# A four-layer graph network on one core: source buckets with a fixed number of tiles, and the low targets of the last layer by counts times resident rows

### What is the reference?

```python
dst = jnp.minimum((6250 * jax.random.uniform(key3, (100000,)) ** 2.0).astype(jnp.int32), 99999)
# src: uniform over 0 .. 6249; both lists are then put in the order of dst

def _L1_gnn_ref(x, edge_index, edge_type, weight, bias):      # "RGCN"
    row, col = (edge_index[0], edge_index[1])
    xt = jnp.einsum('ni,rio->rno', x, weight)
    messages = xt[edge_type, col]
    out = jax.ops.segment_sum(messages, row, num_segments=num_nodes)
    return jax.nn.relu(out + bias)

def _L3_gnn_ref(x, edge_index, W, b):                         # "GCN"
    w = dinv_sqrt[row] * dinv_sqrt[col]
    h = jax.ops.segment_sum(w[:, None] * x[col], row, num_segments=N)
    h = h @ W + b
    return jnp.where(h >= 0, h, LEAKY_ALPHA * h)

edge_index = jnp.stack([src, dst])
h = jnp.maximum(_layernorm(x, axis=-1), 0.0)
x = x + _L0_gnn_ref(h, edge_attr_3, src, dst, ...)
h = jnp.maximum(_layernorm(x, axis=-1), 0.0)
x = x + _L1_gnn_ref(h, edge_index, edge_type_8, ...)
h = jnp.maximum(_layernorm(x, axis=-1), 0.0)
x = x + _L2_gnn_ref(h, edge_index, ...)                       # attention, sums by dst
h = jnp.maximum(_layernorm(x, axis=-1), 0.0)
x = x + _L3_gnn_ref(h, edge_index, L3_gnn_W, L3_gnn_b)
```

### What does the change do?

The source list is loaded as columns of 128 consecutive edges (three loads with rows of 128 words, then transposes on TensorE), so that within a bucket the edges stand in their original order, which is that of `dst`. A source bucket gets a fixed number of tiles: 17 each for the RGCN pass (831 tiles in all), whose product is summed over the bucket in PSUM; the adds on VectorE and the places are gone, and the one-hot matrices of both passes are made on VectorE. For the GCN pass a new `split_stage` counts the edges with a target below 640 in each bucket, and a second `order_stage` lays out two lists: 12 tiles a bucket (586 in all) for the other edges, and 6 tiles a bucket (293) for these. The latter are fetched from no table. Two bf16 one-hot matrices a tile (128 wide for the source, 640 wide for the target) are multiplied into a 640x128 matrix of counts in PSUM, ScalarE copies it out, and five f32 products with the 640 table rows that are held in SBUF add it to the bucket's sum. Where a bucket has more edges than its tiles hold, the fallback flag is set.

```diff
-FIRST = 5
+WHOLE, REST, NEAR = 17, 12, 6
+DEEP = 5
+HOT_LEAD = 8
...
+        def load_rows(eng, to, of, landed):
+            whole, lines, part = sh.E // P // TURN, sh.E // P % TURN, sh.E % P
+            full, ends = whole * TURN * P, sh.E // P * P
+            eng.dma_start(to[:, 0:whole, :], of[0:full].rearrange("(k q w) -> q k w", q=TURN, w=P)).then_inc(landed, 16)
...
+            def turn(f):
+                for k in range(COLS // TURN):
+                    bank, at = turned_bank(f, k)
+                    last = nc.tensor.transpose(bank[:, at:at + TURN], real[f][:, k, :], c.ident[0:TURN, 0:TURN])
+                last.then_inc(turned, 1)
...
+def bucket_pass(nc, c, nm, table, row_of, rel_of, lay, behind, near=None):
+    where = [(b, k) for b in range(NB) for k in range(lay.counts[b])]
...
+        @block.gpsimd
+            for t in range(lay.n):
+                if t >= U:
+                    pool.wait_ge(sums, t - U + 1)
+                nc.gpsimd.indirect_dma_start(got[:, t % U, 0:D], None, table,
+                                             bass.IndirectOffsetOnAxis(row_of[:, t:t + 1], 0)).then_inc(row_in[t % U], 16)
...
+            def one_hot(t):
+                wait_count(dve, sums, t - U + 1)
+                nc.vector.tensor_scalar(hot[:, t % U, :], c.iota[:, :], rel_of[:, t:t + 1], None, ALU.is_equal).then_inc(hots, 1)
+            def near_hot(b, i):
+                t = first_near[b] + i
+                wait_count(dve, near_sums, b - 1)
+                nc.vector.tensor_scalar(hot_to[:, b % 2, i, :], c.iota[:, :], to[:, t:t + 1], None, ALU.is_equal)
+                nc.vector.tensor_scalar(hot_of[:, b % 2, i, :], wide[:, :], of[:, t:t + 1], None, ALU.is_equal).then_inc(near_hots, 1)
...
+            def times_of(b):
+                act.wait_ge(near_sums, b + 1)
+                wait_count(act, near_made, b - 1)
+                for h, (a, z) in enumerate(((0, 4), (4, DEEP))):
+                    last = nc.scalar.copy(times[:, b % 2, a:z, :].rearrange("p a q -> p (a q)"), psA[b % 2][h][:, 0:(z - a) * P])
+                last.then_inc(times_made, 1)
...
+            def near_sum(b):
+                for a in range(DEEP):
+                    for i in range(n):
+                        last = nc.tensor.matmul(psA[b % 2][a // 4][:, a % 4 * P:(a % 4 + 1) * P], hot_of[:, b % 2, i, a * P:(a + 1) * P], hot_to[:, b % 2, i, :],
+                                                start=(i == 0), stop=(i == n - 1))
+                last.then_inc(near_sums, 1)
+            def near_product(b):
+                for a in range(DEEP):
+                    last = nc.tensor.matmul(psS[b % 2][:, 0:D], times[:, b % 2, a, :], rows[:, a, :], start=False, stop=False, skip_group_check=True)
+                last.then_inc(near_made, 1)
+            for t, (b, k) in enumerate(where):
+                pe.wait_ge(hots, t + 1)
+                pe.wait_ge(row_in[t % U], 16 * (t // U + 1))
+                if k == 0:
+                    wait_count(pe, after.read, b - 1)
+                nc.tensor.matmul(psS[b % 2][:, 0:D + 1], hot[:, t % U, :], got[:, t % U, 0:D + 1], start=(k == 0),
+                                 stop=(k == lay.counts[b] - 1), skip_group_check=near is not None).then_inc(sums, 1)
+                if near is not None and k == 1:
+                    near_sum(b)
+                if near is not None and k == 6:
+                    near_product(b)
+                if b:
+                    after.tensor(pe, b - 1, k)
...
-        stage(nc, order_stage, c, "src")
+        stage(nc, order_stage, c, "whole", c.rec_src, chunks_of(c.off["whole"], c.base["whole"], c.layouts["whole"].n, c.rel["whole"], lists))
+        stage(nc, split_stage, c)
+        stage(nc, order_stage, c, "split", c.rec_src,
+              chunks_of(c.off["rest"], c.base["rest"], c.layouts["rest"].n, c.rel["rest"], [(2, c.gather["rest"])])
+              + chunks_of(c.off["near"], c.base["near"], c.layouts["near"].n, c.rel["near"], [(2, c.near_dst)]))
...
-        stage(nc, tile_pass, c, "src", c.xtab, D, "of_type", "plain", behind=RgcnBehind)
+        stage(nc, bucket_pass, c, "rgcn", c.xtab, c.gather["of_type"], c.rel["whole"], c.layouts["whole"], RgcnBehind)
         stage(nc, edge_pass, c, "dst", c.gtab, AW, "src", "attend")
         stage(nc, attention_update, c)
-        stage(nc, tile_pass, c, "src", c.htab, D, "dst", "plain", behind=GcnBehind)
+        stage(nc, bucket_pass, c, "gcn", c.htab, c.gather["rest"], c.rel["rest"], c.layouts["rest"], GcnBehind,
+              (c.rel["near"], c.near_dst, c.htab))
```

More of the change, by code:

```diff
@@ L31 @@
 U = 16
+TURN = 112
 REC = 8
@@ L86, in run @@
         a_round(self.rounds - 1)
[L87 to L102, removed]
         for u in range(lag):
@@ L294, in list_stage @@
         scatter = Scatter(nc, c, other, first, end)
+        if not by_dst:
+            raw = [sb(f"raw{f}", [TURN, COLS // TURN, P], I32) for f in range(3)]
+            real = [r[:, :, :].bitcast(F32) for r in raw]
+            turned, kept, key_ready, rest_ready = sem("turned"), sem("kept"), sem("key_ready"), sem("rest_ready")
         block = st.enter_context(nc.Block())
@@ L357, in _ @@
             dve.wait_ge(key_in, 48)
+            if not by_dst:
+                nc.vector.tensor_copy(real[0][:, :, :].rearrange("q k w -> q (k w)"),
+                                      raw[0][:, :, :].rearrange("q k w -> q (k w)")).then_inc(key_ready, 1)
+                dve.wait_ge(turned, 1)
+                for h in range(2):
+                    bank, (a, z) = turned_half(0, h)
+                    last = nc.vector.tensor_copy(src_i[:, a:z], bank)
+                link(last)
             node_i = dst_i if by_dst else src_i
@@ L402, in _ @@
         def _(pe):
+            def turn(f):
[3 more added lines that the diff above has]
+                last.then_inc(turned, 1)
+            if not by_dst:
+                pe.wait_ge(key_ready, 1)
+                turn(0)
             for d in range(NB):
+                if not by_dst and d == 8:
+                    pe.wait_ge(rest_ready, 2)
+                    turn(1)
+                    turn(2)
                 pe.wait_ge(masked, d + 1)
@@ L436, in place_stage @@
         assert end * U <= HEAD
+        step, each = (P, 1) if kept else (1, COLS)
         def halves(k):
@@ L845, in _, with own_tiles @@
                 ring.run(pe, step, lag=4)
-def sh_rounds(c):
-    return c.sh.NT // U
+def own_tiles(nc, pool, sh, lay, room, own, made):
+    nc.gpsimd.memset(room[:, :], float(P * lay.each)).then_inc(made, 1)
+    nc.gpsimd.memset(own[:, :], 1.0).then_inc(made, 1)
+    pool.wait_ge(made, 2)
+    nc.gpsimd.affine_select(out=room[:, :], in_=room[:, :], compare_op=ALU.not_equal, fill=float(P * lay.last),
+                            base=1 - sh.NB, pattern=[[0, 1]], channel_multiplier=1).then_inc(made, 1)
+    nc.gpsimd.affine_select(out=own[:, :], in_=own[:, :], compare_op=ALU.is_ge, fill=0.0,
+                            base=0, pattern=[[1, lay.chunks * P]], channel_multiplier=-lay.each).then_inc(made, 1)
+    pool.wait_ge(made, 4)
+    nc.gpsimd.affine_select(out=own[:, :], in_=own[:, :], compare_op=ALU.is_ge, fill=0.0,
+                            base=lay.each - 1, pattern=[[-1, lay.chunks * P]], channel_multiplier=lay.each).then_inc(made, 1)
 class TileTables:
@@ L914, in tensor @@
             pe.wait_ge(self.lates, 1)
-            kept = sh_rounds(c) - FIRST
-            nc.tensor.matmul(psX[0:1, 2 * CH + 1:2 * CH + 2], c.ones[0:kept, 0:1], self.late[0:kept, 0:1], start=True, stop=True).then_inc(self.flagged, 1)
+            nc.tensor.matmul(psX[0:1, 2 * CH + 1:2 * CH + 2], c.ones[0:NB, 0:1], self.late[0:NB, 0:1], start=True, stop=True).then_inc(self.flagged, 1)
+            pe.wait_ge(self.begun, 1)
+            for k in range(CH):
+                nc.tensor.matmul(psX[:, 2 * CH + 8 + 2 * k:2 * CH + 10 + 2 * k], self.own[0:NB, k * P:(k + 1) * P],
+                                 self.begins[0:NB, :], start=True, stop=True)
         pe.wait_ge(self.listed, 1)
@@ L1041, in order_stage @@
         flat = rec_d.rearrange("e w -> (e w)").unsqueeze(1)
-        many = lambda k: min(P, NT - k * P)
         @block.gpsimd
         def _(pool):
-            for k in range(CH):
+            for k, chunk in enumerate(chunks):
                 nc.gpsimd.indirect_dma_start(rows[:, k, :, :].rearrange("p e w -> p (e w)"), None, flat,
-                                             bass.IndirectOffsetOnAxis(c.off[kind][:, k:k + 1], 0)).then_inc(rows_in[k], 16)
-            scatter.run(pool)
+                                             bass.IndirectOffsetOnAxis(chunk.off, 0)).then_inc(rows_in[k], 16)
@@ L1051, in _ @@
         @block.vector
         def _(dve):
-            for k in range(CH + 1):
-                if k < CH:
+            for k in range(N + 1):
+                if k < N:
                     dve.wait_ge(rows_in[k], 16)
                     wait_count(dve, rel_turned, k - 1)
```

(90 more changed lines are left out.)

443 lines of the change are left out of this document (285 added, 158 removed).

### What did one profiled run look like?

One profiled execution on the slowest core, in us unless ns is written; L12 is line 12 of the kernel. 1 busy time (PEld: TensorE's weight loads), 2 busy tenths in 40 slices (PEclk: granted clock), 3 DMA queues, 4 the chain that ended last, 5 costly groups with the idle time before them and its releaser, 6 DMA issues. The chain is left out here.

```text
span 5501.3 us, 68239 instructions
## 1 busy us (share of the span) xinstructions
PE 3940.9 (72%) x13379; PEld 2338.4 (43%) x13380; DVE 2775.9 (50%) x8255; ACT 2521.1 (46%) x7603; POOL 3961.6 (72%) x4164
## 2 busy tenths in 40 slices
PE   5414777777755995777777768888888767777777
PEld 2302333333344442333333336666666534444444
DVE  6323666666633332444444457777777743333333
ACT  0303777777743110444444446655555554444443
POOL 4675777777777776777777767777777457777776
PEclk8755787777777997687777779899888757777776
DMA  2202333333310442533333333434333233333333
GB/s 58 70 27 72 106 106 106 106 106 105 106 28 19 141 153 89 166 112 112 111 112 112 112 94 108 109 108 109 108 108 107 70 115 111 111 112 112 111 112 99
DMA packets 285822, 555.54 MB, mean 101 GB/s; under 512 B 84413, under 2 KB 176126, under 8 KB 285177
## 3 DMA queue, kind: packets, MB, share of 16 engines
q0 software_dynamic: 186848, 450.43, 29.0%
q1 hardware_dynamic: 84408, 85.97, 4.8%
q10 hardware_dynamic: 14176, 14.92, 0.8%
HBM read 461.15 MB, written 89.82 MB: 100 GB/s over the span
## 5 line engine op out<-in xcount | busy, mean ns | idle before, releaser
L620 POOL DMA_INDIRECT got_attend_src_dst<-dram_gtab,gather_src x832 | 804.4, 967 | 274.0 <-issue 196.3
L522 POOL DMA_INDIRECT dram_rec_src<-rec_src x784 | 765.6, 977 | 287.0 <-issue 240.3
L1533 POOL DMA_INDIRECT got_plain_dst_src<-dram_htab,gather_dst x832 | 789.3, 949 | 253.8 <-issue 159.4
L1533 POOL DMA_INDIRECT got_plain_of_type_src<-dram_xtab,gather_of_type x832 | 788.6, 948 | 253.8 <-issue 149.9
L1533 POOL DMA_INDIRECT got_edge_mlp_src_dst<-dram_ptab,gather_src x832 | 787.6, 947 | 253.7 <-issue 206.4
L1659 PE MATMUL psS_plain_of_type_src<-got_plain_of_type_src,hot_plain_of_type_src 128*128 128x257 f32 x1664 | 717.5, 540 | 266.6 <-issue 153.4
L1659 PE MATMUL psS_plain_dst_src<-got_plain_dst_src,hot_plain_dst_src 128*128 128x257 f32 x1664 | 713.6, 545 | 267.2 <-issue 140.0
L1668 PE MATMUL psS_edge_mlp_src_dst<-msg_edge_mlp_src_dst,hot_edge_mlp_src_dst 128*128 128x256 f32 x1664 | 673.2, 524 | 245.9 <-DVE sage_sums L1556 144.9
L806 PE MATMUL psS_attend_src_dst<-msg_attend_src_dst,hot_attend_src_dst 128*128 128x264 f32 x1664 | 617.4, 458 | 80.0 <-DVE msg_attend_src_dst L692 69.7
L1556 DVE TENSOR_TENSOR sums<-sums,psS_plain_dst_src 128x257 f32 x832 | 351.3, 422 | 555.7 <-PE psS_plain_dst_src L1659 524.6
L1556 DVE TENSOR_TENSOR sums<-sums,psS_plain_of_type_src 128x257 f32 x832 | 351.8, 423 | 523.4 <-PE psS_plain_of_type_src L1659 508.3
(11 more groups left out here) (342 smaller groups left out, 5741.6 us busy)
## 6 DMA issues: line engine op xcount, KB each, us to landing
dram_xtab<-out_tab SPq DMA_DIRECT2D x48, 1024.0 KB
got_edge_mlp_src_dst<-dram_ptab,gather_src POOLq DMA_INDIRECT x832, 3.1
got_plain_of_type_src<-dram_xtab,gather_of_type POOLq DMA_INDIRECT x832, 2.7
got_attend_src_dst<-dram_gtab,gather_src POOLq DMA_INDIRECT x832, 2.8
got_plain_dst_src<-dram_htab,gather_dst POOLq DMA_INDIRECT x832, 2.7
dram_rec_src<-rec_src POOLq DMA_INDIRECT x784, 2.1
dram_gtab<-sums ACTq DMA_DIRECT2D x47, 132.0 KB
x_sb<-x_in SPq DMA_DIRECT2D x1, 6144.0 KB
```

What stands on the lines that cost most here:

```text
L522: nc.gpsimd.indirect_dma_start(edges.to, bass.IndirectOffsetOnAxis(edges.rec[:, column, PLACE:PLACE + 1].bitcast(I32), 0), edges.rec[:, co ...
L620: nc.gpsimd.indirect_dma_start(got[:, t % U, 0:w], None, table, bass.IndirectOffsetOnAxis(row_of[:, t:t + 1], 0)).then_inc(row_in[t % U], 16)
L1533: nc.gpsimd.indirect_dma_start(got[:, t % U, 0:width], None, table, bass.IndirectOffsetOnAxis(row_of[:, t:t + 1], 0)).then_inc(row_in[t % ...
```

### How long did it take before?

| | |
|---|---|
| median of 3 runs | 5498.26 us |
| profiled execution, its own time | 5503.05 us |
| its span in the trace | 5501.3 us |
| PE busy | 3940.9 us (72%) |
| DVE busy | 2775.9 us (50%) |
| ACT busy | 2521.1 us (46%) |
| POOL busy | 3961.6 us (72%) |
| mean granted TensorE clock | 0.768 |
| first gather of the RGCN pass starts | 2215.84 us |
| last gather of the RGCN pass starts | 3256.72 us |
| first gather of the attention pass starts | 3278.38 us |

### What was expected?

The prediction took TensorE to bound the new GCN pass, in place of GpSimd's gathers. Its terms summed as 5498 - 223 + 41 - 10 + 25 = 5331 us; it forecast 5335 us, range 5235 to 5455.

### Did it help?

The kernel now needs 3.5% less time.

The changed kernel takes 5306.83 us (median of 8 runs, 5302.44 to 5314.28) against 5498.7 us of the kernel before in 8 runs: ratio 0.9652, 95% interval 0.9642 to 0.9663, 192 us less. The profiled execution has a span of 5310.6 us.

What follows compares the result with a forecast made beforehand.

Steps and rivals of the forecast that it cites:

- the sum of 5331 us: Whole kernel: 5498 us, less 223 (GCN pass), plus 41 (added stages), less 10 (pass ends), plus 25 (RGCN one-hots).
- the 10 us taken off for the ends of the passes: Ends of the RGCN and GCN passes: one bucket held and not two, no late adds, -10 us.
- fewer gathers: GCN pass: 832 gathers drop to 586, at the old pace 735 us and not 1043, 308 us less.
- that TensorE would bound the new pass: GCN pass: TensorE's added work sets the pace, so only 223 us of the 308 us are saved.
- where VectorE's one-hots hurt: One-hots from SBUF lengthen gathers: 25 us added in the RGCN pass, hidden behind TensorE in the GCN pass.
- The price of the adds: RGCN pass charge: a gather took 1.63 us, not 0.95, while VectorE ran SBUF-to-SBUF adds without a pause.
- the forecast of 820 us: GCN pass: TensorE's work of about 760 us at clock 0.87, taken as 820 us with waits between engines.
- what the change adds ahead of the RGCN pass: Second order stage some 19 us, split stage some 12, transposes and more tile-stage GpSimd work some 10: +41 us.
- The way to the other side: One-hots hold GpSimd up throughout: RGCN +120 us, GCN about 990 us, time about 5600 us; chance of slower 0.12.

### Why was the prediction right, and which steps of it were wrong?

The time came out at 5306.83 us where 5335 us was forecast, with a range of 5235 to 5455; the direction was right, and so was its cause. Several of the other steps were not, and that their errors cancel in part is luck. Against the sum of 5331 us the GCN pass took 25 us less and the RGCN pass 25 us less; the stages ahead of it took 12 us more, the 10 us taken off for the ends of the passes came to nothing on top of that, and the attention pass took 4 us more.

**The main cause, as forecast: fewer gathers.** The GCN pass ran at the pace of GpSimd's indirect gathers, 832 of them at 949 ns with a gap of 0.305 us, 1043 us. The change leaves 586. At the old pace that is 735 us, 308 us less. Of this the pass kept 248 us: it took 814.9 us from its first gather to the end, and 1062.7 us before. With the fixed tiles and the sums in PSUM but all 831 tiles gathered, the kernel took 5524.8 us, 0.5% more than before, so the gain hangs on the missing gathers.

**Wrong: that TensorE would bound the new pass.** The prediction summed TensorE's work to 19.2 us a bucket at a granted clock of 0.70, took it down to about 760 us by the clock of the attention pass, and added 60 us for waits: 820 us, to be set against the 1043 us of the gathers before. On that footing, from the first gather to the last, the pass took 796 us, and for another reason. TensorE was busy 612.5 us of 795, and making it do the count products twice (its busy time rose to 664.0 us) left the time at 5306.93 us. The sum went by the wrong clock: with the added work TensorE was granted 0.94 and not 0.70 or 0.87, so it lies most of the stretch at the upper of its two levels, 2.4 GHz. A gathered tile then took 365.7/586 = 0.62 us and not 0.86, and the five f32 products 128.5/49 = 2.6 us a bucket and not 4.3; the thirty bf16 products took 107.5/49 = 2.2 us, where 3 was the estimate. That is 612.5/49 = 12.5 us of TensorE for each bucket, where the sum had 19.2, or 15.5 at the clock of 0.87.

The Trainium skill, page "TensorE: Matmul & The Clock Gate", section "Part 1: The HAM clock gate (the "warmup" mystery)", says that the share of the clock which passes is set by how busy the array has been of late. The traces agree in part: the clock was 0.70 in the GCN pass before, with 1902 records in 1020 us, and 0.94 after, with 3397 in 795 us. But the busy share that they show was nearly the same, 76% and 77%, so what exactly raised the clock is shown by no run here.

**Wrong: where VectorE's one-hots hurt.** The prediction took them to fill a tenth of the RGCN pass, charged 25 us for them there by the price of gathers beside SBUF-to-SBUF adds (1.63 us each), and said that in the GCN pass they would hide behind TensorE. It was the other way round. In the RGCN pass 831 gathers took 950 ns in the mean beside 831 one-hots of 128x128 f32, and the pass took 1062.3 us against 1062.5: no cost, although they kept VectorE busy for 218.4 us, a fifth of the pass and not a tenth. The price of the adds did not carry over to these compares. In the GCN pass, where six 640-wide one-hots a bucket are added, the gathers grew to 1054 ns, 617.4 - 586 x 0.949 = 61 us, and nothing hid it, since GpSimd was still the engine that sets the pace. With only the 640-wide one-hots moved to ScalarE the gather fell back to 955 ns and the kernel took 5247.71 us, 59 us less than with them on VectorE. This is the whole of the distance between the 308 us that the missing gathers are worth and the 248 us that were seen. That the forecast of 820 us lies only 24 us from the measured 796 is luck: it added 60 us for waits to a bound of TensorE of 760 us, and the pass added 61 us of lengthened gathers to a bound of GpSimd of 735 us.

The Trainium skill, page "SBUF — State Buffer", section "SBUF: two separate sides", says that VectorE and GpSimd share one pair of ports as a lock, held for a whole instruction, and that GpSimd cannot write the descriptors of its DMAs while VectorE runs an instruction that uses both ports. The lengthened gathers agree with that in kind. The 128x128 one-hots cost nothing at one a gather, though they run during gathers too; whether they use both ports, and which port any instruction held, is shown by no run here.

**Undersized: what the change adds ahead of the RGCN pass.** The forecast was +41 us, measured were +53.3 us. The two new stages cost 29.3 us (the first gather of the order stage to the first of the RGCN pass took 17.0 us before and 46.4 after), where 31 were forecast. 5.3 us fall between the first scatter and the order stage; where was not looked into. The term that was far off is the load of the source list: the first scatter starts 18.6 us later, where 10 us were forecast that were to cover the GpSimd work of the tile stage too. In this first stage VectorE writes a mask for each of the 49 buckets, TensorE counts each bucket's edges with two products of its mask, and a scan on VectorE adds the counts up. These are the instructions after, in order of time:

```profile
20.59 13.48 DVE L404 TENSOR_SCALAR masks<-key_src 128x784 bf16<-128x784 bf16 x49
21.01 5.42 PE L460 MATMUL psT_src<-masks,row_of 128*49 128x512 bf16 x16 [2.73 <-DVE masks L404]
31.98 1.78 ACT L351 CAST raw_src<-raw_src 112x896 f32<-112x896 int32 x2 [8.01 <-DMA raw_src<-type_in]
33.81 2.87 PE L447 MATMUL ps_src<-ident,raw_src 112*128 112x112 f32 x14 [7.38 <-ACT raw_src L351]
36.62 15.47 PE L460 MATMUL psT_src<-masks,row_of 128*49 128x512 bf16 x82
52.20 1.78 DVE L428 TENSOR_TENSOR_SCAN incl_src<-allone_src,psT_src 49x784 f32<-49x784 f32 x1 [11.35 <-PE psT_src L460]
```

and this is the scan before:

```profile
33.66 1.78 DVE L388 TENSOR_TENSOR_SCAN incl_src<-allone_src,psT_src 49x784 f32<-49x784 f32 x1 [1.87 <-PE psT_src L406]
```

The masks start 6 us later than before (14.45 us there), which is the longer road of the key, by which a bucket's mask is made. The other 12 us are a wait in TensorE's order: after the eighth bucket's counting products it must transpose the targets and the types, for whose load ScalarE waits until 31.98 us. TensorE stands idle for 7.4 us until 33.81 us, and 82 counting products are then left. They take 15.5 us, for which VectorE, done with the masks at 34.07 us, waits in the end. Before, they kept up with the masks, and the scan started at 33.66 us, not 52.20. That the transposes placed last would win these 12 us is read from the trace and was not tried.

**Wrong, but small: the ends of the passes.** The forecast took 10 us off because one bucket and not two is left behind the last tile. The stretch from the last gather of the RGCN pass to the first of the next went from 21.7 to 20.8 us, and that from the last gather of the GCN pass to the end from 21.1 to 20.2 us: 1.8 us in all. The attention pass with its update took 4.1 us more; why was not looked into.

Together (GCN pass, stages ahead of the RGCN pass, RGCN pass, attention): -247.8 + 53.3 - 0.2 + 4.1 = -190.6 us, which unrounded is the difference of -190.7 us between the two profiled executions.

**The way to the other side** that the prediction named, one-hots that hold GpSimd up for their whole length and a time of 5600 us, did not come. A wide one-hot of 542 ns lengthened the gathers by 61/293 = 0.21 us in the mean, and one of 128x128 in the RGCN pass by nothing that can be measured.

### What carries over to other kernels?

Find the engine whose gaps never grow: here GpSimd went from one gather to the next after 0.30 us throughout the RGCN and the GCN pass, before and after, and then only the number of its instructions and their own length count. Before a new bound is claimed for an engine that gets more work, ask at what clock the rows of its price were taken; here a gathered tile priced at a granted clock of 0.70 was 0.86 us, and at 0.94 it took 0.62 us. And look at the mean duration of the bounding instruction beside each neighbour's work: with the wide one-hots moved to ScalarE, which was nearly idle, each took 1.65 us and not 0.54, and yet the kernel became 59 us faster.

### What did the runs show of the hardware that had not been expected?

- Indirect gathers on GpSimd took 955 ns in the mean with TensorE busy 588 and ScalarE 526 of 735 us, but up to 1.51 us beside 640-wide SBUF-to-SBUF compares on VectorE with bf16 output, and with each compare written twice up to 2.41 us. Whether it is the width, the output type or the lack of pauses was not taken apart.
- What a gather pays goes with where it begins: 1.34 us in the mean for the 148 that began during a wide compare, 1.02 us for the 45 that met one later, 0.95 us for the rest.
- Compares of 128x128 f32 at one a gather left it at 950 ns in the RGCN pass; 27 of its 831 gathers took 1.00 to 1.08 us, all beside such compares.
- Twice the wide compares does not make twice the harm: +61 us for the first 293, +31 us in the timed runs for as many again.
- With the small products done twice, the granted clock of TensorE was 0.96 in the stretch, and 51 us more of its busy time left the kernel's time where it was (+0.1 us).
